# Scaling the gathered rows of the relation hop: one VectorE operation in place of five on ScalarE

**Profile.** How to read it: one execution, slowest core, us unless ns; L and a number is a source line. 1 busy time by engine, 2 the same in 40 slices (tenths; PEclk the granted TensorE clock), 3 DMA queues, 4 the chain that set the end, 5 groups by cost and what they waited for, 6 DMA issues and landing times.

```text
span 13954.2 us, 338061 instructions
## 1 busy us (share of the span) xinstructions
PE 9808.9 (70%) x100358; PEld 8098.9 (58%) x100358; DVE 7895.2 (57%) x33887; ACT 3732.6 (27%) x10785; POOL 9085.6 (65%) x9275
## 2 busy tenths in 40 slices
PE   0888888776776767776756666656666658888887
PEld 0666666455665656655645555545555546666665
DVE  3677777487777777777751111111111157777776
ACT  0444444144444444444420000000000012222222
POOL 1777777177777777777755555555555527777776
PEclk9999999577777777777778888888888869999999
DMA  6211111354444454554466677677666721111112
GB/s 166 46 34 34 34 34 34 89 156 147 145 144 145 145 151 145 147 147 145 145 202 232 229 233 235 229 229 235 227 232 228 234 77 31 31 31 31 31 31 45
DMA packets 1141461, 1844.40 MB, mean 132 GB/s; under 512 B 514329, under 2 KB 726422, under 8 KB 1104454
## 3 DMA queue, kind: packets, MB, share of 16 engines
q1 hardware_dynamic: 607594, 1388.15, 28.6%
q0 software_dynamic: 297312, 309.50, 12.1%
q10 hardware_dynamic: 235504, 133.48, 3.6%
HBM read 1324.27 MB, written 542.05 MB: 134 GB/s over the span
## 4 chain that ended last, share of the span: by engine, by line
POOL 24%; DMA 22%; PE 21%; issue 15%; SPq 6%; DVE 5%; ACT 4%; ACTq 2%; POOLq 0%; DVEq 0%
POOL rows L584 24%; DMA agg<-summed 18%; PE bank L875 12%; ACT rows L676 4%; PE bank L842 4%; SPq L403 3%; SPq L375 2%; DMA wide<-a_dram 1%; PE bank L852 1%; PE bank L815 1%; PE bank L846 1%; DVE attr L1075 1%; DVE hot L1159 1%; DMA rows<-table,idx_now 1%; DMA wide<-agg 1%
## 5 line engine op out<-in xcount | busy, mean ns | idle before, releaser
L584 POOL DMA_INDIRECT rows<-table,idx_now x9175 | 9001.7, 981 | 4540.6 <-issue 3365.1
L852 PE MATMUL bank<-wide,hs 128*64 128x64 f32 (+1 forms) x60368 | 3743.2, 272 | 1696.6 <-DMA wide<-a_dram 1462.5
L852 PEld LDWEIGHTS bank<-wide,hs 128*64 128x64 f32 x60368 | 3123.2, 152 | 2283.8 <-DMA wide<-a_dram 1584.0
L875 PE MATMUL bank<-hot 128*128 128x196 f32 (+1 forms) x16448 | 4051.3, 385 | 204.5 <-DVE hot L1159 156.7
L693 ACT COPY wide<-bank 128x392 f32<-128x392 f32 x4928 | 2390.0, 486 | 3710.0 <-PE bank L875 3638.7
L875 PEld LDWEIGHTS bank<-hot 128*128 128x128 f32 (+1 forms) x16448 | 2985.7, 210 | 565.8 <-DVE hot L1159 274.6
L842 PE MATMUL bank<-rows,pick 128*64 128x64 f32 (+1 forms) x18350 | 1556.1, 237 | 1678.2 <-ACT rows L676 1108.8
L1123 DVE TENSOR_SCALAR carry<-iota_col,carry_at 64x1 f32<-64x1 f32 x1835 | 370.0, 202 | 4039.6 <-PE bank L846 4010.4
L1159 DVE TENSOR_SCALAR hot<-iota_row,rec 128x196 f32<-128x196 f32 x6592 | 2635.4, 400 | 0.0
L842 PEld LDWEIGHTS bank<-rows,pick 128*64 128x64 f32 x18350 | 1361.8, 149 | 2072.4 <-ACT rows L676 1339.8
L1158 DVE TENSOR_SCALAR hot<-iota_row,rec 128x128 f32<-128x128 f32 x6592 | 1869.5, 284 | 32.4 <-issue 17.8
(11 more groups left out here) (143 smaller groups left out, 1854.2 us busy)
## 6 DMA issues: line engine op xcount, KB each, us to landing
wide<-a_dram SPq DMA_DIRECT2D x896, 896.0 KB
a_dram<-wide SPq DMA_DIRECT2D x128, 1792.0 KB
a_dram<-wide SPq DMA_DIRECT2D x128, 1344.0 KB
rows<-table,idx_now POOLq DMA_INDIRECT x9175
attr<-in_edge_attr ACTq DMA_DIRECT2D x126, 800.0 KB
table<-wide SPq DMA_DIRECT2D x49, 512.0 KB, 3.2
agg<-summed SPq DMA_DIRECT2D x1210, 16.0 KB
table<-hs SPq DMA_DIRECT2D x4, 3136.0 KB, 8.8
```

The costliest lines, as they stand in the source:

```text
L584: pool.indirect_dma_start(out=rows[:, slot, k, 0:D], out_offset=None, in_=table[h], in_offset=bass.IndirectOffsetOnAxis(ap=idx_now[:, slot ...
L852: return nc.tensor.matmul(d_acc[b][half, 0:cols], hs[:, c, :], block_c, start=(c < 2), stop=(c >= NC - 2))
L875: last = nc.tensor.matmul(build[j % 2][:, t * KEYS:(t + 1) * KEYS], hot_of[:, j % RING, t, 0:P], hot_of[:, j % RING, t, P:P + KEYS], start ...
```

**Old kernel.**

- median of 3 runs: 13947.05 us (13923.06 to 13958.22)
- profiled execution, its own time: 13956.05 us
- span of its profile: 13954.2 us
- TensorE, VectorE, ScalarE, GpSimd busy in the span: 70%, 57%, 27%, 65%
- the same from 3000 to 5000 us, in the relation hop: 1401.6, 1505.7, 866.5, 1495.8 us of 2000
- granted TensorE clock there: 0.77

**Computes.**

```python
    def _L1_gnn_ref(feat, edge_src, edge_dst, etype, attention, weight, h_bias, loop_weight):
        proj = jnp.einsum('ni,rio->rno', feat, weight)
        m = (proj[etype, edge_src] + h_bias) * attention
        agg = jax.ops.segment_sum(m, edge_dst, num_segments=feat.shape[0])
        return agg + feat @ loop_weight
...
    h = jnp.maximum(_layernorm(x, axis=-1), 0.0)
    x = x + _L1_gnn_ref(h, src, dst, edge_type_8, edge_weight1, L1_gnn_weight, L1_gnn_h_bias, L1_gnn_loop_weight)
```

**Modification.** The helper that scaled on ScalarE is gone, and with it the call. VectorE multiplies the five tiles of the slot at once by the attention, broadcast over the 64 features, behind the copy of the next indices. TensorE waits on the same semaphore as before.

```diff
@@ block.scalar @@
-            def scale(i, g, n, slot):
-                act.wait_ge(gathered[slot], slot_rows(1, i, g, n))
-                for k in range(K):
-                    row = rows[:, slot, k, 0:D]
-                    last = nc.scalar.mul(row, row, weight[:, bass.ds(i * (g * K) + (n * K + k), 1)])
-                last.then_inc(scaled, 1)
-
@@ the loop of block.scalar @@
-                                if h == 1:
-                                    scale(i, g, g0 + s, s % U)
                                 evacuate(h, i, g, g0 + s, s)
@@ block.vector, picks @@
                 dve.wait_ge(gathered[slot], slot_rows(h, i, g, n))
                 nc.vector.tensor_copy(idx_now[:, slot * K:(slot + 1) * K],
                                       idx_all[:, bass.ds(i * (g * K) + (at + U * K), K)]).then_inc(idx_ready, 1)
+                if h == 1:
+                    w = weight[:, bass.ds(i * (g * K) + n * K, K)].rearrange("p (k o) -> p k o", o=1)
+                    nc.vector.tensor_tensor(rows[:, slot, :, 0:D], rows[:, slot, :, 0:D], w.to_broadcast([P, K, D]),
+                                            ALU.mult).then_inc(scaled, 1)
```

**Predicted.** GpSimd was to replace TensorE as the relation hop's limit: 6.65 + 0.4 = 7.05 us a group, 0.17 us above the present pace, about 100 us over 625 groups, taken as 70 us lost: 14015 us, range 13820 to 14110 us.

**Effect.** The edit hardly moved the run time (+0.33%).

| | before | after |
|---|---|---|
| median | 13947.05 us (13923.06 to 13958.22) | 13981.3 us (13957.75 to 14020.25), 7 runs each |
| ratio to before | | 1.0033, 95% interval 1.0018 to 1.0049 |
| profiled execution, its own time | 13956.05 us | 13957.75 us, the fastest of its seven |
| first to last group of the relation hop | 2829.5 to 7146.5: 4317.0 us | 2823.1 to 7156.1: 4333.0 us |
| busy 3000 to 5000 us: TensorE, VectorE, ScalarE, GpSimd | 1401.6, 1505.7, 866.5, 1495.8 us | 1302.3, 1578.2, 510.6, 1563.9 us |

The kernel became slower by about 0.3%. The first and the last group are taken from the copy of the other weight into column 64 of the rows, of which there is one in each of the 625 groups (the time divided by 624 is the mean pace: 6.92 us before, 6.94 us after). The trace of after is that of its fastest run: 16 us are lost in the hop there, while the medians differ by 34 us.

A forecast was written before the change was run, and what follows sets the result against it.

The forecast's parts named there:

- TensorE's wait for ScalarE goes, and GpSimd becomes the limit: Relation hop: TensorE's 1.77 us wait a group should go; TensorE then needs about 5.2 us, VectorE 5.7 us, GpSimd limits.
- Without an effect on the gathers the pace would be 6.65 us: GpSimd in the relation hop: five gathers of 1025 ns with about 0.30 us of issue between them, 6.65 us a group.
- The new operation adds 0.4 us a group to the gathers: GpSimd's gathers: 0.75 to 0.9 of the new VectorE operation's 0.5 us is added, making the pace 7.05 us a group.
- forecast loss of 70 us: Relation hop: 0.17 us a group over 625 groups, about 100 us lost, set at 70 as part may fall into issue gaps.
- GpSimd stands still during a product of two tensors: During VectorE's long product a gather took 2.15 instead of 0.94 us, nearly the 1.3 us overlap, so GpSimd seems to stop.
- The strongest rival: The short operation does not hold gathers up: pace 6.65 us, 625 x 0.23 us won, 13800 us; chance of faster 0.32.

The follow-up runs named there:

- two two-tensor operations: Kernel after, with a second VectorE two-tensor operation of the same size right behind the scaling, its product going to an unread tile; 14088.6 us, 1.0120 of before.

**Why the prediction was right, and where its sizes were off.**

**The main cause.** The change swapped one limit for another of nearly the same pace. Before, TensorE set the pace of the relation hop, since it waited at the end of every group for ScalarE's five scalings. After it, GpSimd does: in 4000 us it is busy 3121.7 us, spends 853.3 us in issue gaps and waits 27 us for anybody. And the new VectorE operation lengthens the gathers on GpSimd. With the operation taken out and nothing else changed, a gather took 1040 instead of 1081 ns, the hop 4205.4 instead of 4333.0 us, and the kernel 0.9936 of the time before instead of 1.0033. So the hop won 111.6 us by the end of ScalarE's scaling and lost 127.6 us by the new operation; the kernel as a whole lost 0.33% (interval 0.18 to 0.49%). The loss is clear of noise, but the interval lies on both sides of the 0.3% up to which the prediction counts two times as equal.

**"TensorE's wait for ScalarE goes, and GpSimd becomes the limit": right.** The wait of 1030.5 us fell away. What came in its place, 673 us in which TensorE waits for the scaling, is lateness of the gathers handed on: VectorE stood 593 us for gathered rows. With one gather in five left out, and every other engine's work unchanged, the hop fell from 4333 to 3706 us.

**"Without an effect on the gathers the pace would be 6.65 us": too small.** Without the scaling it was 4000/595 = 6.72 us. The term took the gather's 1025 ns from a trace in which TensorE set the pace; with that limit gone the gathers took 1040 ns although nothing had been added to VectorE: more of their time fell to gathers that began during its one-hot operations (first two rows of the table below, 0.30 against 0.19 us a group). The win that was set at 0.23 us a group, about 144 us, measured 111.6 us over the hop.

**"The new operation adds 0.4 us a group to the gathers": right in direction, about twice too large.** It added 5 x (1.081 - 1.040) = 0.2 us, and the hops differ by 127.6/624 = 0.20 us. The duration of the operation was right (0.5 us estimated, 486 ns measured). The 0.4 us rested on a rule drawn from one row: a gather stands still for as long as it overlaps such an operation. It holds for a gather that begins during one: in the trace of after, 116 of the 118 gathers that began during the product of 1600 elements, at least 0.15 us before its end, ended 0.80 to 0.84 us after that product, where an undisturbed gather takes 0.94 us in all. It does not hold for a gather already under way: one that had begun 0.14 us before the new operation kept its 0.94 us, and so did most others (0.944 us is the median of the 461 gathers in flight when it began). Only 144 gathers began during one of the 576 operations, while the forecast let nearly every operation count. The two errors have opposite signs: 6.65 + 0.4 = 7.05 us was forecast, and 6.72 + 0.22 = 6.94 us was measured in the same window (0.20 us by the whole hops), against 6.88 us before. Hence a forecast loss of 70 us, and 34 us by the medians. The mechanism was forecast rightly; that the number came out so near is in part luck, since the win was overrated by 0.07 us a group and the cost by 0.2 us.

**"GpSimd stands still during a product of two tensors": true for gathers that begin in it, but operations of one tensor hold gathers up too.** Sorting the gathers from 3000 to 7000 us by the VectorE operation that had last begun, and still ran, when they began shows where the time goes. The table has what they took beyond 0.944 us (the median gather before), in us a group:

| VectorE was running | before | after | no scaling | one operation, one tensor | five of 64 elements, one tensor |
|---|---|---|---|---|---|
| one-hots for the adjacency blocks (one tensor) | 0.18 | 0.27 | 0.25 | 0.15 | 0.41 |
| one-hots for the sum, `pick` (one tensor) | 0.01 | 0.07 | 0.05 | 0.03 | 0.03 |
| the scaling | | 0.12 | | 0.10 | 0.12 |
| the product of 1600 (two tensors) | 0.21 | 0.22 | 0.18 | 0.21 | 0.23 |
| anything else, or nothing | 0.01 | 0.00 | 0.00 | 0.00 | 0.01 |

In after, the 734 gathers that began with VectorE idle took 0.962 us at most, and the 116 that began during the reduction of 1600 elements 0.948 us at most. So the gathers are lengthened by what VectorE does when they begin, and not by their own transfers. Of the 0.20 us a group that the new operation costs, 0.12 us are gathers that began during it. The rest began in other operations of VectorE, the same work as without the scaling but met at other moments.

With a single operation of the same 320 elements that reads one tensor and one value per partition, at the same place, the gathers took 1042 ns on average, and the kernel 0.9941 of before. The gathers that began during it were lengthened nearly as much (0.10 us a group); most of the saving, 0.12 us a group, came from gathers that began during the one-hots for the adjacency blocks. Whether the second tensor costs by itself, or the shorter operation (424 against 486 ns) only moved the gathers to other moments, no run here separates. Five operations of one tensor, 64 elements each, lengthened the gathers to 1104 ns and the kernel to 1.0049 of before. The Trainium skill, in "SBUF — State Buffer", section "Who interferes with whom", says that a VectorE instruction with two inputs in SBUF contends with a GpSimd instruction that reads SBUF, and that one with a single input outside the two-port modes does not. The trace agrees for two inputs (the 116 gathers above). Operations with a single input lengthened gathers too (1.39 us for the 134 that began during the one-tensor scaling); whether they ran in such a mode, no trace here tells. The same section calls the contention an exclusive lock held for the whole instruction. The trace agrees for a gather that begins during the product. In the other order it shows no such lock: no scaling took more than 561 ns (median 492), so it hardly ever stood behind a gather.

**The strongest rival, gathers untouched and about 13800 us: it was the right price for the other branch.** The kernel without the scaling took 0.9936 of before, and the one with a one-tensor operation 0.9941, which is 13858 and 13865 us on the scale of 13947. So a kernel with a scaling on VectorE can end there; the two-tensor form did not.

**Was it worth taking the scaling off ScalarE?** Not beside this operation. The kernel before with the same two-tensor operation added, its product unread and the scalings left on ScalarE, took 1.0031 of before, as much as the kernel after. That the two hops agree to within 0.3 us is taken for chance, since the limits differ: in that kernel TensorE still waited 1028.8 us for ScalarE, GpSimd waited 111 us for TensorE, and its gathers took 1049 ns.

**The gathers of about 3 us.** Gathers over 2.8 us numbered 0 before, 27 after, 3 without scaling, 2 with the one-tensor operation, 44 with the five small ones and 73 with two two-tensor operations, in 4000 us each. The part of them beyond 0.944 us is 0.11 us a group in after and 0.01 us without scaling. All 27 lie over a run of at least eleven one-hot operations, each begun before the last had ended, and 26 end 0.20 to 0.25 us after the first small operation behind the run (64 x 1 elements) began.

**What stays open:** why some gathers that begin in such a run are held to its end and most are not (the median of those that begin in it is 0.954 us); why the scaling, itself not part of the run, makes the long ones more frequent; and why five small one-tensor operations raise the share of the gathers that began in one-hots from 0.27 to 0.41 us a group.

**What to carry to other kernels.**

Where an engine that is not the limit waits for little (here GpSimd, 167 us of 4000), price its own pace before unloading the one that is the limit: it takes over at once, and the win ends there. Then price what the moved work does to that second engine: a VectorE operation with two tensor operands, placed beside a stream of indirect gathers from GpSimd, cost it 0.2 us each time here, as much as was won, while the one-tensor operation of the same size cost 0.04 us. Read such a price by what VectorE is running when each gather begins, over many gathers and not from one row. A duration from a trace in which the engine still had pauses can be too short for one without them: here 1025 ns became 1040 ns.

**What the runs showed of the hardware that was not expected.**

- A gather can be lengthened from its usual 0.94 us to 3 us and more (4.3 us at most in the window of after) when it begins in or just before an unbroken run of VectorE's one-hot operations, which have one tensor operand; the mean hides it, and only a count of long ones (27 against 0) shows it.
- What VectorE is running at a gather's beginning decides: during a product of two tensors the gather ends 0.80 to 0.84 us after the product (116 of 118), during a reduction or with VectorE idle it keeps its 0.94 us (850 gathers, 0.962 us at most).
- Five one-tensor operations of 64 elements a partition cost the gathers more (1104 ns) than one of 320 elements (1042 ns), though the gathers that began during the operations themselves differ little (0.12 and 0.10 us a group).
- The two-tensor operation itself is not delayed by the gathers: 470 to 561 ns over all 625 groups.
- VectorE's busy share does not give the length of the gathers: 1040 ns at 77%, 1042 ns at 82% (one-tensor scaling), 1081 ns at 80% (after), 1104 ns at 85% (five small ones), 1168 ns at 92% (four gathers in place of five).
